# Paged attention on one core: transposes three units and value products four units behind the scores

## The edit

TensorE's order becomes: the scores of unit u, the transposes of unit u-3, the value products of unit u-4. The new keys' part of a sequence is transposed in the third step of the next sequence and multiplied in its fourth, instead of in the second and third. ScalarE's copies of the transposed tiles and VectorE's `keep_fresh` move along, and one more unit is drained at the end of each phase. The gathers and loads, the buffers and the amount of work on every engine stay as they are: `PG = 2` is there before and after.

```diff
--- before.py
+++ after.py
@@ -1634,13 +1634,13 @@
                     u = i * NU + m
                     j = i if m >= HH else i - 1
                     scores(i, m, first)
-                    if not (first and m < 2):
-                        turn((m - 2) % NU, u - 2)
-                    if m % HH == 1 and not (first and m < HH):
+                    if not (first and m < 3):
+                        turn((m - 3) % NU, u - 3)
+                    if m % HH == 2 and not (first and m < HH):
                         turn_fresh(j * 2 + 1 - m // HH, 1 - m // HH)
-                    if not (first and m < 3):
-                        values(i if m >= 3 else i - 1, (m - 3) % NU, u - 3)
-                    if m % HH == 2 and not (first and m < HH):
+                    if not (first and m < 4):
+                        values(i if m >= 4 else i - 1, (m - 4) % NU, u - 4)
+                    if m % HH == 3 and not (first and m < HH):
                         values_fresh(j, 1 - m // HH)
             keep_going(k, pe, sps[:, 0, 0, :], 2)
             pe.wait_ge(mask_ready, 1)
@@ -1649,6 +1649,8 @@
             blank.then_inc(blank_done, 1)
             peeled(pe, NB // 2, body)
             U = NB * HH
+            turn(NU - 3, U - 3)
+            values(NB // 2 - 1, NU - 4, U - 4)
             turn(NU - 2, U - 2)
             values(NB // 2 - 1, NU - 3, U - 3)
             turn(NU - 1, U - 1)
@@ -1681,8 +1683,9 @@
                 for m in range(NU):
                     us, u = m % 2, i * NU + m
                     s, b = m // HH, i * 2 + m // HH
+                    if not (first and m < 3):
+                        keep((m - 3) % NU, u - 3)
                     if not (first and m < 2):
-                        keep((m - 2) % NU, u - 2)
                         act.wait_ge(rv_ready, u - 1)
                     act.wait_ge(low_done, u + 1)
                     if not (first and m < 4):
@@ -1697,6 +1700,7 @@
             with act.Fori(1, NB // 2 - 1) as i:
                 body(i, False, False)
             body(NB // 2 - 1, False, True)
+            keep(NU - 3, NB * HH - 3)
             keep(NU - 2, NB * HH - 2)
             keep(NU - 1, NB * HH - 1)
 
```

## The computation

```python
kc = k_cache[block_table].reshape(bsz, L, HK, D)       # L = 16 pages x 32
vc = v_cache[block_table].reshape(bsz, L, HK, D)
k_all = jnp.concatenate([kc, k], axis=1)
v_all = jnp.concatenate([vc, v], axis=1)
...
scores = jnp.einsum('bqhd,bkhd->bhqk', q, k_all) * SCALE
scores = jnp.where(valid[:, None, None, :], scores, -1e+30)
probs = jax.nn.softmax(scores, axis=-1)
o = jnp.einsum('bhqk,bkhd->bqhd', probs, v_all)
```

## The kernel as it stood

| | |
|---|---|
| Median of 3 runs | 1521.4 us (1519.86 to 1525.24) |
| Profiled execution, its own time | 1526.68 us |
| Its span in the profile | 1524.9 us |
| Busy over the span | PE 94%, PEld 78%, DVE 64%, POOL 44%, ACT 42% |
| 480 to 520 us, in the attention of the first half | PE 40.00 of 40.00 us, DVE 32.05, ACT 22.36, POOL 25.27, DMA share 0.74, granted clock 1.00 |
| 1060 to 1100 us, in that of the second half | PE 40.00 of 40.00 us, DVE 32.01, ACT 22.26, POOL 24.96, DMA share 0.75, granted clock 1.00 |

### Its profile

How to read it: one execution, slowest core, us unless ns; L and a number is a source line. 1 busy time by engine, 2 the same in 40 slices (tenths; PEclk the granted TensorE clock), 3 DMA queues, 4 the chain that set the end, 5 groups by cost and what they waited for, 6 DMA issues and landing times. The chain is left out here.

```text
span 1524.9 us, 30656 instructions
## 1 busy us (share of the span) xinstructions
PE 1434.1 (94%) x8091; PEld 1187.5 (78%) x8091; DVE 981.0 (64%) x2543; ACT 641.3 (42%) x1797; POOL 677.5 (44%) x796
## 2 busy tenths in 40 slices
PE   2889789999899999999899999999999999899998
PEld 2868456888688888888787888688888888787787
DVE  8634650877478887777543487577878777445443
ACT  1011122766455555555211566555555555312211
POOL 6042140666556666666400466666666666100300
PEclk9989888999899999999999999999999999999999
DMA  5710325111367777776213211177777777311101
GB/s 169 278 48 1 110 69 152 49 35 28 111 186 220 221 223 208 216 216 203 90 49 110 70 49 31 38 225 210 220 221 220 212 217 220 108 48 55 67 28 42
DMA packets 198011, 201.03 MB, mean 132 GB/s; under 512 B 26531, under 2 KB 158659, under 8 KB 196804
## 3 DMA queue, kind: packets, MB, share of 16 engines
q1 hardware_dynamic: 145476, 110.29, 23.9%
q0 software_dynamic: 25408, 77.75, 16.8%
q10 hardware_dynamic: 27072, 12.33, 2.8%
HBM read 189.70 MB, written 10.57 MB: 131 GB/s over the span
## 5 line engine op out<-in xcount | busy, mean ns | idle before, releaser
L1569 POOL DMA_INDIRECT vb<-in_vrows,vidx x256 | 247.7, 968 | 164.2 <-PE ops L1621 102.5
L1734 DVE CUSTOM_DVE_ANT_0 smin<-sps,mask 128x576 f32<-128x576 f32 x256 | 193.8, 757 | 123.4 <-PE sps L1593 120.0
L1621 PE MATMUL ops<-pT,vb 128*128 128x128 f32 x2048 | 270.9, 275 | 0.6 <-DMA vb<-in_vrows,vidx 0.6
L1667 ACT COPY pT<-tps 128x512 f32<-128x512 f32 x256 | 150.1, 586 | 283.3 <-PE tps L1603 282.3
L1454 POOL TENSOR_TENSOR qc<-qc,qs 128x256 f32<-128x256 f32 x160 | 158.5, 1010 | 229.5 <-DVE qs L1434 229.3
L1621 PEld LDWEIGHTS ops<-pT,vb 128*128 128x128 f32 x2048 | 249.4, 192 | 0.8 <-DMA vb<-in_vrows,vidx 0.8
L1690 ACT ACTIVATE pm<-smin,low 128x544 f32<-128x544 f32 x256 | 191.8, 749 | 13.0 <-DVE low L1734 11.2
L1591 PE MATMUL sps<-kq 128*128 128x288 f32 x512 | 168.8, 412 | 4.9 <-DMA kq<-in_kpages 3.2
L1316 PE MATMUL pq<-wh,x3h 128*128 128x512 f32 x384 | 159.3, 415 | 4.1 <-PEq L153 4.1
L1603 PE MATMUL tps<-cst,pm 128*128 128x128 f32 x1024 | 154.6, 274 | 2.0 <-DVE pm L1754 2.0
L1593 PE MATMUL sps<-kq 128*128 128x256 f32 x512 | 153.7, 382 | 0.0
(11 more groups left out here) (353 smaller groups left out, 2547.6 us busy)
## 6 DMA issues: line engine op xcount, KB each, us to landing
kq<-in_kpages SPq DMA_DIRECT2D x772, 64.0 KB
kq<-in_wqkv SPq DMA_DIRECT2D x48, 256.0 KB, 2.6
toep<-scratch_kpad SPq DMA_DIRECT2D x16, 512.0 KB, 4.9
kq<-in_kpages ACTq DMA_DIRECT2D x124, 64.0 KB
worw<-in_wo SPq DMA_DIRECT2D x28, 256.0 KB, 2.7
rtab<-scratch_ropetab SPq DMA_DIRECT2D x2, 2048.0 KB, 11.4
scratch_vnew<-qc SPq DMA_DIRECT2D x64, 64.0 KB, 1.8
vb<-in_vrows,vidx POOLq DMA_INDIRECT x256
```

Of the source, the lines that this page charges most:

```text
L1569: pool.indirect_dma_start(vb[:, s, c, :], None, vrows, bass.IndirectOffsetOnAxis(vidx[:, s, c:c + 1], 0)).then_inc(v_in[s], 16)
L1621: last = pe.matmul(ops[:, s, h * P:(h + 1) * P], vb[:, s, c, h * HD:(h + 1) * HD], pT[:, us, c * P:(c + 1) * P], start=(h == 0 and c == 0) ...
L1667: act.copy(pT[:, us, :], tps[:, 0, :]).then_inc(pT_kept, 1)
L1734: dve.tensor_tensor_reduce(out=sm[:, us, :].rearrange("p (j n) -> p j n", j=2), in0=sps[:, us, :, 0:CA], in1=mask[:].rearrange("p (j n) -> ...
```

## Expected

The prediction took TensorE to bound the attention. From 1521.4 us it took 1 us for less waiting, added 1 us for filling and draining and 3 us for key stalls: about 1524 us, range 1518 to 1541 us.

## On the chip

Slower: a run takes 1.9% more time than it did.

| | before | after |
|---|---|---|
| Median | 1522.8 us (1519.86 to 1525.24, 4 runs) | 1550.4 us (1548.65 to 1554.68, 4 runs) |
| Span of the profiled execution | 1524.9 us | 1552.9 us |
| First scores to the last copy of the outputs, first attention | 402.59 to 731.10 = 328.5 us | 400.26 to 742.63 = 342.4 us |
| The same, second attention | 986.31 to 1310.72 = 324.4 us | 997.75 to 1337.35 = 339.6 us |

The kernel became 1.9% slower: ratio 1.0186, 95% interval 1.0156 to 1.0217. The two attention phases account for +13.9 and +15.2 us; the rest of the program, at -1 us, is unchanged.

The account below looks back on a forecast made before the run.

Parts of the forecast that it names:

- TensorE bounds the attention, and the later transposes can give back 2 us at most.: In the attention, TensorE's work stays the same; one more unit before the transposes can save only its 2.0 us of waiting.
- GpSimd's release moves by 2.25 us and takes the key gathers with it.: On GpSimd, value gathers wait for a product now one unit, about 2.25 us, later; the second key gather shifts equally.
- The pages land 1.5 us behind the issue of the second gather, just in time.: Second key gather issued until 663.41 us, pages landing at about 664.9 us, scores that need them starting at 665.00 us.
- the strongest case against itself: Landing takes 1.5 us plus 0.3 us; each sequence waits 0.2 to 0.3 us for keys, about 1538 us; slower: 0.40.
- A stall of 0 to 0.2 us in each sequence: TensorE's wait for gathered keys in some 60 sequences, on average about 0.05 us, 3 us together.
- The sum.: Whole kernel: 1521.4 - 1 + 1 + 3, about 1524 us; within 0.3% of no change given 0.50.
- The filling and the draining of the pipeline: One unit of transposes and value products moves from each phase's filling to its end, costing 0 to 4.5 us for both.

## Afterwards

### Why the time rose where no change was forecast

The main cause: the value products release GpSimd, and the change moved them one unit later. GpSimd issues four value gathers and then two key gathers in one queue, so the key gathers of the next sequence start some 2.3 us closer to the scores that need them, and in every other sequence the keys come after TensorE needs them. In the changed kernel TensorE waited 31 times for gathered key pages, 22.7 us together, and the two attentions grew by 13.9 and 15.2 us, where the whole span grew by 28 us. With the old order of TensorE and only GpSimd's wait one unit later, which moves the release by 3.1 instead of 2.25 us, the kernel took 1574.3 us against 1523.1 us. With only the value products later and the transposes at their old place it took 1556.9 us. With the change kept and the key gathers issued ahead of the value gathers it took 1535.0 us, and its first attention was back at its old 320 us from first to last scores.

Point by point:

- **"TensorE bounds the attention, and the later transposes can give back 2 us at most."** Right. The transposes' idle time went from 2.0 us to 0.0.
- **"GpSimd's release moves by 2.25 us and takes the key gathers with it."** Right: the first value gather of a sequence started 2.14 us ahead of the next first scores before, and starts 0.12 us behind them after, a shift of 2.26 us. The end of the last key issue moved 0.1 us further than that.
- **"The pages land 1.5 us behind the issue of the second gather, just in time."** This is the step that failed. It left a margin of 0.1 us; in sequences 5 to 18 of the first attention every other one was 0.4 to 0.8 us late. One of them, from the changed kernel: the scores were due at 661.97 us (652.00 + 9.97), and the issue ended at 660.61 us, 1.36 us ahead of that instead of the forecast 1.59 us. The last update of the gather's semaphore stands in the trace at 662.11 us, 1.50 us behind the issue, and the scores started at 662.43 us, 0.32 us later still. So 0.46 us of lateness stand against a margin of 0.09 us: 0.32 us from the semaphore to the matmul, and 0.23 us by which the issue ended closer to the scores. Of these 0.23 us, 0.12 us were there to be seen in the kernel before. Its second gather was issued until 3.84 us and until 3.72 us ahead of the scores in turn, and the forecast took the larger:

```profile
642.93 0.95 POOL L1569 DMA_INDIRECT vb<-in_vrows,vidx  x1 [1.70 <-PE ops L1621]
...
650.35 0.96 POOL L1564 DMA_INDIRECT kq<-in_kpages,kidx  x1 [0.30 <-issue]
...
655.03 0.65 PE L1591 MATMUL sps<-kq 128*128 128x288 f32 x2
```

  That the landing took the forecast 1.5 us was luck. The figure came from the moment at which the DMA queues fell quiet in the kernel before, 662.65 us. The semaphore of that gather has its last recorded update at 663.49 us, 2.33 us behind its issue, and nobody waited for it. In the kernel with the late release, the scores started 2.99 and 2.92 us behind the start of the gather, against 2.86 us here. The forecast named 0.3 us for the semaphore and contention only as the strongest case against itself, at 1538 us, and its range, 1518 to 1541 us, ended below the measured 1550.4 us. The Trainium skill, in "DMA: Bandwidth & Descriptors", section "Anatomy of one DMA", puts a fixed cost of about 2.0 us on a transfer issued by GpSimd, and says that most of it passes between the last data and the semaphore. The trace agrees that time passes there, but shows less of it: in the changed kernel the last packet of this gather ended at 661.74 us, 0.37 us ahead of the semaphore's last update at 662.11 us.
- **"A stall of 0 to 0.2 us in each sequence, or 0.2 to 0.3 us in the strongest case."** The form was wrong too. The value product that releases GpSimd stands in the step just ahead of the first scores of a sequence, so when those scores stall, GpSimd is already released: at 662.08 us it began its gathers, 0.35 us ahead of the stalled scores at 662.43 us. The next chain so has a head start and its keys are in time. The stalls came as one long (10.6 us on average), one short (10.06 us) sequence, and a lateness costs about half of itself for each sequence. The same halving fits the kernel with only the release later, which lost 0.68 us a sequence where a lateness of 1.2 us had been reckoned.
- **The sum.** The forecast put 3 us on all stalls. By the starts of the first scores, ordinary sequences lost about 17 us in both attentions together. Two further pieces are of the same kind. Once in each attention GpSimd pauses for 2.1 us between the two key gathers of one sequence. It did so before, where the slack swallowed it and the sequence took 10.19 us; now that sequence takes 12.29 us, and its counterpart in the second attention 11.55 us. Together this is 3.7 us more than before. The sequence before the last of each attention took 12.1 and 11.9 us, 4.1 us more than before, as the keys of the last one came late:

```profile
720.96 1.07 POOL L1564 DMA_INDIRECT kq<-in_kpages,kidx  x1 [0.30 <-issue]
721.54 0.40 SPq L1545 DMA_DIRECT2D kq<-in_wo  x1
...
725.69 0.75 PE L1591 MATMUL sps<-kq 128*128 128x288 f32 x2 [1.99 <-DMA kq<-in_kpages,kidx]
```

  The gather was issued 4.7 us ahead of the scores, and its semaphore has its last update at 725.37 us, 3.3 us behind the end of the issue instead of 1.5 us. The load of output weights (`in_wo`), which starts 0.6 us behind the gather, may be what delays it; that was not tried.
- **The filling and the draining of the pipeline**, forecast at 0 to 4.5 us together and put into the sum at 1 us. They came to about 4 us: 2.5 us in the first two sequences of the two attentions, and 1.4 us from the last sequence's first scores to the last copy. The filling showed in the second attention. With one unit of transposes and products fewer to do there, TensorE waited 4.3 us for the second sequence's pages instead of 1.1 us, which left the first sequence at 8.96 us against 8.82 us, and then ran at the lower level of its clock. The kernel before, and then the changed one:

```profile
991.00:996.00 5.00, 3.28 (x20) 2.42 (x19) 2.81 (x9) 2.58 (x6) 3.78 (x5) 1.00 0.85 253
996.00:1001.00 5.00, 5.00 (x38) 4.51 (x37) 3.58 (x11) 2.83 (x6) 3.33 (x6) 1.00 0.87 257
```

```profile
1002.00:1007.00 5.00, 0.70 (x5) 0.50 (x4) 3.24 (x12) 2.27 (x5) 3.78 (x5) 0.82 0.88 259
1007.00:1012.00 5.00, 5.00 (x18) 4.28 (x18) 1.49 (x5) 1.32 (x3) 3.57 (x6) 0.50 0.86 260
1012.00:1017.00 5.00, 5.00 (x36) 4.51 (x36) 3.29 (x11) 2.86 (x6) 0.20 (x1) 1.00 0.41 112
```

  The columns are the stretch, its length, busy us (and instructions) of PE, PEld, DVE, ACT and POOL, the granted clock, the DMA share and GB/s. At a granted clock of 0.50, that is 1.2 GHz, TensorE ran 18 matmuls in 5 us and at 1.00, 2.4 GHz, 36. Before, the clock stayed at 1.00 there, and the sequence took 10.07 us instead of 12.60 us. In the first attention the second sequence took 11.72 us in both kernels. The Trainium skill, in "TensorE: Matmul & The Clock Gate", section "What's actually happening", calls the lower clock the default that activity lifts; this trace agrees, as the fall follows an almost idle stretch (0.70 of 5 us busy) and the rise a full one. With the key gathers issued first, 12 us stay between the medians and 13.6 us between the profiled spans; of the latter 8.5 us lie in the second attention, which also began with such a wait and a clock of 0.50. That these edges come from the change and not from another start of the loads was not isolated.

### What to carry to other kernels

When work on the bounding engine is moved later, look at what its completion releases and at everything that stands behind that release in the same queue; here the loser was a load that had nothing to do with the moved product. Measure the slack of such a load from the end of its issue up to the instruction that waits for it, in several cycles and not in one: here two neighbouring sequences differed by 0.12 us. Do not take the landing from the quiet of the queues, which here came 0.8 us ahead of the semaphore's last update, and add the time from the semaphore to the waiting instruction, here 0.3 us. A margin of 0.1 us on a cycle of 10 us is no margin, since pauses that had been hidden also come to light.

### What the runs showed of the hardware

- From the start of a 128-row gather of 64 KB (0.96 to 1.18 us of issue on GpSimd) to the matmul that waits for it passed 2.8 to 3.2 us in the stalled sequences among 5 to 18 of the changed kernel's first attention, and 2.92 and 2.99 us in two sequences with the late release. In the changed kernel 1.5 to 1.9 us of it lay between the end of the issue and the last update of the semaphore.
- A release from TensorE reached GpSimd's next gather 0.8 us later: the product ended at 661.27 us, the gather started at 662.08 us.
- GpSimd's queue paused for about 2.1 us once in each attention, between two gathers with nothing to wait for. In the first attention of the kernel before, and then of the changed kernel:

```profile
588.97 0.98 POOL L1564 DMA_INDIRECT kq<-in_kpages,kidx  x1 [0.81 <-POOL vidx L1557]
592.03 1.18 POOL L1564 DMA_INDIRECT kq<-in_kpages,kidx  x1 [2.09 <-PE ops L1621]
...
597.60 0.95 POOL L1564 DMA_INDIRECT kq<-in_kpages,kidx  x1 [2.09 <-PE ops L1621]
```

  The releaser named is an inference: this gather waits for no product. Both kernels pause at the same sequence. What causes the pause stayed open.
- In the kernel before with the key gathers issued first, the last of four value gathers in a row (128 rows of 2 KB each) was issued until 618.02 us, and TensorE waited until 621.34 us, 3.3 us later.
